# Combining the outputs of the first experts: one group of four in each quarter is summed by GpSimd, in operations over 512 columns, and the other three by VectorE

## The chip, the cores and the metric

The program runs on one core of a Trainium2 chip. The metric is the time of one execution on the device in microseconds; the figure for the kernel before is the median of three runs. The engines are TensorE (PE, its weight loads PEld), VectorE (DVE), ScalarE (ACT), GpSimd (POOL) and SyncE (SP), which here issues most transfers.

## The reference

Two layers, each a graph attention and then a mixture of experts, each added to x. What matters here is the end of the first mixture and the start of the second attention:

```python
out = jnp.zeros_like(x)
for ei in range(NUM_EXPERTS):                      # 4 experts
    g = jnp.where(topk_i == ei, w, 0.0).sum(-1)    # gate of each node
    hh = jax.nn.gelu(x @ W1[ei] + b1[ei], approximate=False)
    out = out + g[..., None] * (hh @ W2[ei] + b2[ei])
...
x = x + out
f = _layernorm(x)                                  # features of the next attention
s1 = f @ W1.T + b1
s2 = f @ W2.T
u, v = s1 @ Ww[0] + bw[0], s2 @ Ww[0]
```

There are 8192 nodes with 128 features. The next attention's result keeps half of the features f, which is why f itself is added to x as well.

## The kernel before

The 8192 nodes are 64 tiles of 128 nodes. `X[:, t, :]` holds the 128 features of tile t, so that a partition is a node of the tile. The stage in question is `combine_project`. Its inputs are the outputs of the four first experts for every node, not yet weighted, in DRAM (`y0`), and the gates `G[:, t, e]`. Four tiles make a group: 16 groups, 4 experts each. A group's outputs, 128 x 4 x 512 floats (1 MB), come into one of eight buffers `YB[g % 8]`; groups 0 to 7 are loaded ahead of the stage, at the end of the stage before (line 1546), and groups 8 to 15 by SyncE in `outputs` (line 2745), when the group that used the buffer is done.

The stage goes through four quarters of four groups (16 tiles). Each engine has its own program, written out in order, and the engines wait for each other by semaphores:

- VectorE, `combine(g)`: for each expert and each of four tiles one SCALAR_TENSOR_TENSOR over 128 columns, X = YB * gate + X, sixteen for a group (line 2852). Each expert's last one raises `added`, and the next expert waits for it.
- VectorE, `statistics(q)`: sixteen BN_STATS over a quarter's tiles and six small operations that give the variance (lines 2860 to 2868). `scales(q)`: the reciprocal of the root and the shift (2873, 2874), written after the first group of the next quarter. `add_rows(q)`: four operations X + F over 512 columns (2880), after the last group of the next quarter.
- ScalarE: for each quarter it copies two of the second layer's experts' weights, as TensorE has turned them, to `wrow` and sends them out (2813 to 2818), takes the root of the variance (2825), normalises sixteen tiles into F (2828) and copies what TensorE has transposed (2835).
- TensorE: turns the weights of two experts for each quarter (2770, 2772), transposes F (2794), and multiplies it for the scores (2778).
- SyncE: fetches the weights (2739, 2740) and groups 8 to 15 (2745), in one queue: the weights of experts 0 to 3, groups 8 to 11, the weights of experts 4 and 5, groups 12 to 15, the last weights.
- GpSimd: two memsets of `wrow` (2728), nothing else in this stage.

VectorE's order in the stage is

```python
for q in range(Q):
    for g in range(max(1, q * QG), (q + 1) * QG):
        combine(g)
        if q and g == q * QG:
            scales(q - 1)
    if q:
        add_rows(q - 1)
    statistics(q)
scales(Q - 1)
add_rows(Q - 1)
```

with `combine(0)` ahead of it. Two other places of the program are spoken of: in the first attention stage, GpSimd scatters records and copies 24 columns for each batch (line 900, in `scatter_records`), while VectorE multiplies attention weights over 1024 columns (line 1826).

Of the kernel before, what the change touches and what calls it, by code (L numbers as in the profile page):

```python
# [8 lines left out]
ALU = mybir.AluOpType  # L9
# [10 lines left out]
P = 128  # L20
# [2654 lines left out]
def combine_project(nc, ident, X, F, G, y, YB, y_in, w1, w2, w3, wts, row_w, dcol, low, levels, W1, b1, W2, Ww, bw):  # L2675


    T, D = X.shape[1], X.shape[2]
    NE = G.shape[2]
    GQ = BANK // P  # L2680
    NG = T // GQ
    NY = len(YB)
# [5 lines left out]
    QG, QT, QE = NG // Q, T // Q, NE1 // Q  # L2688
    NT = 3
    assert NG == 2 * NY and NE1 == 8 and GQ == 4  # L2690
    with Phase(nc, "cmb") as ph:
# [18 lines left out]
        TP = ph.psum("tp", [P, NT, BANK])  # L2710
        SC = ph.psum("sc", [P, BANK])
        MS = ph.psum("ms", [P, BANK])
        added, clear_ok, turned, w_copied = ph.sems("added", "clear_ok", "turned", "w_copied")
        raw_in = [ph.sem(f"raw_in{b}") for b in range(2)]
        w_out = [ph.sem(f"w_out{b}") for b in range(2)]
        p_in, rep_ok, c_ok, c_out, var_ok, sqrt_ok, rstd_ok, dve_step, f_ok, t_ok, t_out, d_ok = ph.sems(
# [4 lines left out]
        def quarter(q):  # L2721
            return slice(q * QT, (q + 1) * QT)

        with nc.Block() as block:
            @block.gpsimd
            def _(pool):
                for b in range(2):
                    ins = nc.gpsimd.memset(wrow[b][:], 0.0)
                ins.then_inc(clear_ok, 1)

            @block.sync
            def _(sp):
                def fetch(e):
                    b = e % 2
                    if e >= 2:
                        sp.wait_ge(turned, e - 1)
                    for s, w in enumerate((w1, w3)):
                        for k, (o, n) in enumerate(parts):
                            sp.dma_start(raw[b][0:n, s, k, :], w[e, o:o + n, :]).then_inc(raw_in[b], 16)
                    sp.dma_start(raw2[b][:], w2[e]).then_inc(raw_in[b], 16)  # L2740

                def outputs(some):
                    for g in some:
                        sp.wait_ge(added, (g - NY + 1) * NE)
                        sp.dma_start(YB[g % NY][:], y[1 + g * NE:1 + (g + 1) * NE].rearrange("e p c -> p e c")).then_inc(y_in[g % NY], 16)

                sp.dma_start(wcol[:], Ww.rearrange("o h -> h o")).then_inc(p_in, 16)
                sp.dma_start(W[:, 0, :], W1).then_inc(p_in, 16)
                sp.dma_start(W[:, 1, :], W2).then_inc(p_in, 16)
                sp.dma_start(bias[:, 0:1], b1.rearrange("(h o) -> h o", o=1)).then_inc(p_in, 16)  # L2750
                sp.dma_start(bias[:, 1:2], bw.rearrange("(o c) -> o c", o=1).to_broadcast([P, 1])).then_inc(p_in, 16)
                for e in range(4):
                    fetch(e)
                outputs(range(NY, NY + NY // 2))
                for e in range(4, 6):
                    fetch(e)
                outputs(range(NY + NY // 2, NG))
                for e in range(6, NE1):
                    fetch(e)
# [82 lines left out]
            def _(dve):  # L2842
                step = Chain(dve, dve_step)

                def combine(g):
                    dve.wait_ge(y_in[g % NY], 16 * (g // NY + 1))
                    for e in range(NE):
                        if e:
                            dve.wait_ge(added, g * NE + e)
                        for k in range(GQ):  # L2850
                            t = g * GQ + k
                            ins = nc.vector.scalar_tensor_tensor(out=X[:, t, :], in0=YB[g % NY][:, e, k * D:(k + 1) * D], scalar=G[:, t, e:e + 1],
                                                                 in1=X[:, t, :], op0=ALU.mult, op1=ALU.add)
                        ins.then_inc(added, 1)

                def statistics(q):
                    qs = quarter(q)
                    dve.wait_ge(added, (q + 1) * QG * NE)
                    for t in range(q * QT, (q + 1) * QT):
                        ins = nc.vector.bn_stats(st6[:, t, :], X[:, t, :])  # L2860
                    step(ins)
                    step(nc.vector.tensor_tensor(shift[:, qs], st6[:, qs, 1], st6[:, qs, 4], ALU.subtract))
                    step(nc.vector.tensor_tensor(shift[:, qs], shift[:, qs], shift[:, qs], ALU.mult))
                    step(nc.vector.tensor_tensor(var[:, qs], st6[:, qs, 2], st6[:, qs, 5], ALU.add))
                    step(nc.vector.scalar_tensor_tensor(out=var[:, qs], in0=shift[:, qs], scalar=D / 4.0, in1=var[:, qs], op0=ALU.mult, op1=ALU.add))
                    step(nc.vector.tensor_scalar(var[:, qs], var[:, qs], 1.0 / D, EPS, ALU.mult, ALU.add))
                    dve.sem_inc(var_ok, 1)
                    step(nc.vector.tensor_tensor(mean[:, qs], st6[:, qs, 1], st6[:, qs, 4], ALU.add))

                def scales(q):  # L2870
                    qs = quarter(q)
                    dve.wait_ge(sqrt_ok, q + 1)
                    step(nc.vector.reciprocal(rstd[:, qs], rstd[:, qs]))
                    step(nc.vector.scalar_tensor_tensor(out=shift[:, qs], in0=mean[:, qs], scalar=-0.5, in1=rstd[:, qs], op0=ALU.mult, op1=ALU.mult))
                    dve.sem_inc(rstd_ok, 1)

                def add_rows(q):
                    for g in range(q * QG, (q + 1) * QG):
                        dve.wait_ge(f_ok, g + 1)
                        nc.vector.tensor_tensor(X[:, 4 * g:4 * g + 4, :], X[:, 4 * g:4 * g + 4, :], F[:, 4 * g:4 * g + 4, :], ALU.add)  # L2880

                dve.wait_ge(p_in, 80)
                nc.vector.tensor_copy(wrep[:], wcol[:].to_broadcast([HID, P])).then_inc(rep_ok, 1)
                combine(0)
                dve.wait_ge(c_ok, 1)
                nc.vector.tensor_tensor(bias[:, 2:3], MS[:, 2:3], bias[:, 1:2], ALU.add)
                nc.vector.tensor_copy(c12[:], MS[:, 0:2]).then_inc(c_out, 1)
                for q in range(Q):
                    for g in range(max(1, q * QG), (q + 1) * QG):
                        combine(g)  # L2890
                        if q and g == q * QG:
                            scales(q - 1)
# [3 lines that stand above are left out]
# [113 lines left out]
```

## Time and profile before

| what | us |
|---|---|
| median of three runs (3286.57 to 3292.06) | 3290.14 |
| the profiled execution | 3290.39 |
| its span, first to last instruction | 3288.8 |
| VectorE busy in the span | 2273.6 (69%) |
| TensorE busy in the span | 2459.5 (75%) |
| GpSimd busy in the span | 1109.6 (34%) |
| line 2852 in all, 256 operations of 347 ns | 72.2 |

The profile is one execution as the hardware recorded it. Busy time is the sum of the instructions' own times, so an engine that works through the span in different stages can be the limit in one of them while its share over the whole is low. The stage here takes about 4% of the span, from 2244 to 2372 us. Consecutive operations of VectorE can overlap in the record by some tens of ns.

### The profile page before, as it was taken

How to read it: one execution, taken by the hardware profiler on the slowest of the kernel's cores; microseconds unless marked ns; L12 is line 12 of the kernel's file. 1: busy time of each engine (PE TensorE's matmuls, PEld its weight loads, DVE VectorE, ACT ScalarE, POOL GpSimd, SP SyncE). 2: the span in 40 equal slices, each digit the busy share in tenths (PEclk: the TensorE clock that was granted, in tenths of full speed). 3: DMA queues.
4: the chain of work that ended last, by engine and by line, in shares of the span. 5: the costliest groups of instructions: out<-in, count | busy, mean ns of one | idle time of the engine just before them, and what ended most of it. 6: DMA issues, size and time to landing. Idle time of an engine off the chain costs nothing. (4 is left out here: it accounts for less than half of the span.)

```text
span 3288.8 us, 54219 instructions
## 1 busy us (share of the span) xinstructions
PE 2459.5 (75%) x16366; PEld 1655.6 (50%) x16366; DVE 2273.6 (69%) x4140; ACT 1371.9 (42%) x2280; POOL 1109.6 (34%) x1035
## 2 busy tenths in 40 slices
PE   0352222499999999999559999742599999859994
PEld 0252112344444444444246777641488888736662
DVE  9999989788787887887765555678744444423333
ACT  6230100287787887887445555202421111112221
POOL 0000020477777710000007777720002222224442
PEclk9999999899999999999859999755599999979997
DMA  4999799455554453454222222206345555434446
GB/s 167 364 354 409 309 385 411 164 198 182 184 200 170 173 222 147 185 207 156 87 46 51 58 55 58 36 4 221 118 137 160 155 158 160 122 113 124 125 126 216
DMA packets 230746, 568.58 MB, mean 173 GB/s; under 512 B 52113, under 2 KB 93944, under 8 KB 221038
## 3 DMA queue, kind: packets, MB, share of 16 engines
q1 hardware_dynamic: 134678, 372.15, 32.7%
q10 hardware_dynamic: 64408, 168.00, 13.8%
q0 software_dynamic: 31552, 27.13, 3.9%
q8 instruction: 51, 0.84, 0.1%
q14 instruction: 57, 0.47, 0.0%
HBM read 443.12 MB, written 125.87 MB: 173 GB/s over the span
## 5 line engine op out<-in xcount | busy, mean ns | idle before, releaser
L1898 PE MATMUL at_out<-at_pt,top_H 128*128 128x512 f32 x2048 | 930.7, 601 | 29.9 <-ACT at_agg L1750 29.9
L1740 ACT ACTIVATE at_rl<-at_qrow,at_less,at_steep 128x512 f32<-128x512 f32 x1024 | 742.8, 802 | 81.3 <-DVE at_pt L1826 56.7
L1826 DVE SCALAR_TENSOR_TENSOR at_pt<-at_rl,at_turned 128x1024 f32<-128x1024 f32 x512 | 626.0, 1223 | 155.2 <-PE at_out L1898 84.8
L1898 PEld LDWEIGHTS at_out<-at_pt,top_H 128*128 128x128 f32 x2048 | 372.7, 190 | 433.3 <-issue 390.5
L2117 PE MATMUL at_out<-at_parts,at_a 128*128 128x258 f16 x4096 | 462.1, 274 | 11.4 <-ACT at_parts L2146 11.4
L2117 PEld LDWEIGHTS at_out<-at_parts,at_a 128*128 128x128 fp8e4 x4096 | 400.0, 98 | 65.6 <-issue 11.5
L907 POOL DMA_INDIRECT rec<-at_part x304 | 394.9, 1299 | 106.6 <-issue 88.9
L1169 POOL DMA_INDIRECT edges_GT<-tab,gat_RC x320 | 346.7, 1083 | 100.2 <-issue 91.7
L2065 POOL DMA_INDIRECT slots<-at_Y,at_dest x128 | 122.9, 960 | 399.3 <-DVEq L2291 363.3
L652 PE MATMUL pack_bp<-top_weights,sort_recs 128*128 128x8 bf16 x1696 | 76.0, 170 | 234.3 <-DMA sort_recs<-in_adj_dram 234.3
L2669 POOL DMA_INDIRECT y<-ex_YS,ex_to x156 | 153.4, 983 | 199.9 <-DVE ex_YS L2650 160.1
L2558 PE MATMUL ex_hp<-ex_XS,ex_WB 128*128 128x512 f32 (+1 forms) x472 | 217.1, 596 | 2.1 <-DMA ex_WB<-wts 2.1
L2629 DVE TENSOR_TENSOR ex_HH<-ex_SU,ex_hp 128x512 f32<-128x512 f32 (+1 forms) x118 | 80.9, 686 | 163.1 <-ACT ex_SU L2602 163.1
L652 PEld LDWEIGHTS pack_bp<-top_weights,sort_recs 128*128 128x128 fp8e4 x1696 | 61.9, 106 | 249.7 <-DMA sort_recs<-in_adj_dram 141.3
L1146 POOL IOTA edges_node_no<- 128x128 f32 x1 | 0.2, 238 | 551.1 <-POOLq L67 551.1
L2602 ACT ACTIVATE ex_SU<-ex_hp 128x512 f32<-128x512 f32 (+1 forms) x118 | 70.3, 596 | 235.2 <-PE ex_hp L2558 235.2
L1817 DVE TENSOR_SCALAR at_turned<-at_packed 128x512 uint16<-128x512 uint16 x520 | 148.0, 286 | 0.0
L1420 PE MATMUL edges_hp<-top_H,edges_up 128*128 x256 | 129.4, 630 | 19.7 <-ACT f_YB L1372 18.8
L1469 PE MATMUL edges_lk<-f_YB 128*128 128x64 bf16 x928 | 119.3, 301 | 28.4 <-DVE f_YB L925 28.4
L861 PE MATMUL bucket_bp<-top_weights,bucket_raw 128*128 128x8 bf16 x960 | 44.1, 170 | 127.2 <-DMA bucket_raw<-in_adj_dram 127.2
L397 POOL DMA_DIRECT2D packed_adj<-sort_recs x18 | 14.1, 782 | 369.7 <-ACT sort_recs L560 369.7
L1431 PEld LDWEIGHTS edges_yp<-edges_down,f_YB 128*128 128x128 f32 x1024 | 126.1, 194 | 13.7 <-issue 11.8
(549 smaller groups left out, 3564.4 us busy)
## 6 DMA issues: line engine op xcount, KB each, us to landing
sort_recs<-in_adj_dram SPq DMA_DIRECT2D x212, 512.0 KB, 8.9
at_adj<-in_adj_dram SPq DMA_DIRECT2D x192, 512.0 KB, 7.1
adjT<-at_turned ACTq DMA_DIRECT2D x64, 1024.0 KB
at_a<-adjT SPq DMA_DIRECT2D x128, 512.0 KB, 3.6
bucket_raw<-in_adj_dram ACTq DMA_DIRECT2D x120, 512.0 KB, 10.2
ex_WB<-wts SPq DMA_DIRECT2D x42, 533.0 KB, 3.7
y<-f_YB ACTq DMA_DIRECT2D x64, 256.0 KB, 2.1
f_YB<-y SPq DMA_DIRECT2D x16, 1024.0 KB, 10.3
```

Source lines behind the costliest of these rows:

```text
L652: ins = nc.tensor.matmul(BP[:, u % 2, o:o + WORDS // 4], raw_bits[s % NR][:, k * P:(k + 1) * P, 0], weights[:], start=True, stop=True)
L907: pool.indirect_dma_start(rec, bass.IndirectOffsetOnAxis(ap=part[h][:, c, 2:3], axis=0), part[h][:, c, 0:2], None, bounds_check=LAST, oob_ ...
L1169: pool.indirect_dma_start(GT[g][:, c, :], None, tab, bass.IndirectOffsetOnAxis(ap=RC[g][:, c, 1:2], axis=0)).then_inc(gt_in[g][j % 2], 16)
L1420: nc.tensor.matmul(HP[:, k, :], up[:, e, k * P:(k + 1) * P], XT[:, bass.ds(slab[0] * GQ, GQ), :], start=True, stop=True).then_inc(h_ok, 1)
L1431: ins = nc.tensor.matmul(YP[:, q * D:(q + 1) * D], HH[e % 2][k][:, q * P:(q + 1) * P], down[:, e, k, :], start=False, stop=(q == GQ - 1 an ...
L1740: ins = nc.scalar.activation(RL[v % NBUF][:, k, :], qrow[:], ACT.Relu, bias=less[:], scale=steep[:, u:u + 1])
L1817: ins = nc.vector.tensor_scalar(planes[m % 2][:, :, :, b, :], PK[:, m * JP:(m + 1) * JP, :].rearrange("p j (t w) -> p j t w", t=RT), b, 0x ...
L1826: nc.vector.scalar_tensor_tensor(out=PT[v % NBUF][:], in0=RL[v % NBUF][:], scalar=1.0, in1=AT[v // VP % 2][:, 2 * (v % VP):2 * (v % VP) + ...
L1898: ins = nc.tensor.matmul(OUT[:], H[:, u, :], PT[v % NBUF][:, k, :], start=(u == 0), stop=(u == T - 1))
L2117: ins = nc.tensor.matmul(OUT[:, g, x, 0:2 * D1], ones[c % NBUF][:, j, x * P:(x + 1) * P], parts[:, u].rearrange("p k d -> p (k d)"), start ...
L2558: ins = nc.tensor.matmul(HP[0:n, k, s, :], WB[b][:, w:w + n], XS[b][:], start=True, stop=True)
L2669: pool.indirect_dma_start(y, bass.IndirectOffsetOnAxis(ap=to[b][:, q:q + 1], axis=0), YS[b][:, q, :], None, bounds_check=2 * N - 1, oob_is ...
```

## The change

GpSimd sums the last group of each quarter: groups 3, 7, 11 and 15 (`BESIDE` is 3). For each expert it multiplies the group's 512 columns in place by the gates, which are spread over the 128 columns of a tile, and then adds the four products to X, one after the other: four multiplications and four additions of 128x512 floats for a group. Two new semaphores, `scaled_p` and `added_p`, count them. VectorE sums the other three groups as before, and its counts of `added` are renumbered (`by_dve`, `n`). The statistics of a quarter wait for both engines, and the loads of groups 11 and 15 wait for `added_p`.

```diff
--- before.py
+++ after.py
@@ -2710,7 +2710,8 @@
         TP = ph.psum("tp", [P, NT, BANK])
         SC = ph.psum("sc", [P, BANK])
         MS = ph.psum("ms", [P, BANK])
-        added, clear_ok, turned, w_copied = ph.sems("added", "clear_ok", "turned", "w_copied")
+        added, added_p, scaled_p, clear_ok, turned, w_copied = ph.sems("added", "added_p", "scaled_p", "clear_ok", "turned", "w_copied")
+        BESIDE = QG - 1
         raw_in = [ph.sem(f"raw_in{b}") for b in range(2)]
         w_out = [ph.sem(f"w_out{b}") for b in range(2)]
         p_in, rep_ok, c_ok, c_out, var_ok, sqrt_ok, rstd_ok, dve_step, f_ok, t_ok, t_out, d_ok = ph.sems(
@@ -2727,9 +2728,24 @@
                 for b in range(2):
                     ins = nc.gpsimd.memset(wrow[b][:], 0.0)
                 ins.then_inc(clear_ok, 1)
+                for n, g in enumerate(range(BESIDE, NG, QG)):
+                    pool.wait_ge(y_in[g % NY], 16 * (g // NY + 1))
+                    lines = X[:, g * GQ:(g + 1) * GQ, :]
+                    for e in range(NE):
+                        term = YB[g % NY][:, e, :].rearrange("p (k d) -> p k d", k=GQ)
+                        nc.gpsimd.tensor_tensor(term, term, G[:, g * GQ:(g + 1) * GQ, e:e + 1].to_broadcast([P, GQ, D]), ALU.mult).then_inc(scaled_p, 1)
+                    for e in range(NE):
+                        term = YB[g % NY][:, e, :].rearrange("p (k d) -> p k d", k=GQ)
+                        pool.wait_ge(scaled_p, n * NE + e + 1)
+                        if e:
+                            pool.wait_ge(added_p, n * NE + e)
+                        nc.gpsimd.tensor_tensor(lines, lines, term, ALU.add).then_inc(added_p, 1)
 
             @block.sync
             def _(sp):
+                def by_dve(g):
+                    return g // QG * (QG - 1) + g % QG + 1
+
                 def fetch(e):
                     b = e % 2
                     if e >= 2:
@@ -2741,7 +2757,10 @@
 
                 def outputs(some):
                     for g in some:
-                        sp.wait_ge(added, (g - NY + 1) * NE)
+                        if g % QG == BESIDE:
+                            sp.wait_ge(added_p, (g - NY + 1) // QG * NE)
+                        else:
+                            sp.wait_ge(added, by_dve(g - NY) * NE)
                         sp.dma_start(YB[g % NY][:], y[1 + g * NE:1 + (g + 1) * NE].rearrange("e p c -> p e c")).then_inc(y_in[g % NY], 16)
 
                 sp.dma_start(wcol[:], Ww.rearrange("o h -> h o")).then_inc(p_in, 16)
@@ -2843,10 +2862,11 @@
                 step = Chain(dve, dve_step)
 
                 def combine(g):
+                    n = g // QG * (QG - 1) + g % QG
                     dve.wait_ge(y_in[g % NY], 16 * (g // NY + 1))
                     for e in range(NE):
                         if e:
-                            dve.wait_ge(added, g * NE + e)
+                            dve.wait_ge(added, n * NE + e)
                         for k in range(GQ):
                             t = g * GQ + k
                             ins = nc.vector.scalar_tensor_tensor(out=X[:, t, :], in0=YB[g % NY][:, e, k * D:(k + 1) * D], scalar=G[:, t, e:e + 1],
@@ -2855,7 +2875,8 @@
 
                 def statistics(q):
                     qs = quarter(q)
-                    dve.wait_ge(added, (q + 1) * QG * NE)
+                    dve.wait_ge(added, (q + 1) * (QG - 1) * NE)
+                    dve.wait_ge(added_p, (q + 1) * NE)
                     for t in range(q * QT, (q + 1) * QT):
                         ins = nc.vector.bn_stats(st6[:, t, :], X[:, t, :])
                     step(ins)
@@ -2886,7 +2907,7 @@
                 nc.vector.tensor_tensor(bias[:, 2:3], MS[:, 2:3], bias[:, 1:2], ALU.add)
                 nc.vector.tensor_copy(c12[:], MS[:, 0:2]).then_inc(c_out, 1)
                 for q in range(Q):
-                    for g in range(max(1, q * QG), (q + 1) * QG):
+                    for g in range(max(1, q * QG), (q + 1) * QG - 1):
                         combine(g)
                         if q and g == q * QG:
                             scales(q - 1)
```

GpSimd's own program in this stage (cmb_wrow: the rows that the weights go out from; f_YB: the buffers YB; f_G: the gates; top_X: X), before:

```order
L66 ISA x3
L2725 UNCONDITIONAL_BRANCH
L2728 MEMSET cmb_wrow 128x1066 x2
L2724 UNCONDITIONAL_BRANCH
L66 ISA x2
```

and with the change:

```order
L66 ISA x3
L2726 UNCONDITIONAL_BRANCH
L2729 MEMSET cmb_wrow 128x1066 x2
L2736 TENSOR_TENSOR f_YB<-f_YB,f_G 128x512 x4
L2742 TENSOR_TENSOR top_X<-top_X,f_YB 128x512 x4
L2736 TENSOR_TENSOR f_YB<-f_YB,f_G 128x512 x4
L2742 TENSOR_TENSOR top_X<-top_X,f_YB 128x512 x4
L2736 TENSOR_TENSOR f_YB<-f_YB,f_G 128x512 x4
L2742 TENSOR_TENSOR top_X<-top_X,f_YB 128x512 x4
L2736 TENSOR_TENSOR f_YB<-f_YB,f_G 128x512 x4
L2742 TENSOR_TENSOR top_X<-top_X,f_YB 128x512 x4
L2725 UNCONDITIONAL_BRANCH
```

The memsets stay first; 32 operations stand behind them, four times four multiplications and four additions.

VectorE's program from the first quarter's groups 1 to 3 to the second quarter's adds (cmb_st: the statistics; cmb_small: mean, variance, root and shift; top_H: F), before:

```order
L2852 SCALAR_TENSOR_TENSOR top_X<-f_YB,f_G,top_X 128x128 x48
L2860 BN_STATS cmb_st<-top_X 128x6 x16
...
L2852 SCALAR_TENSOR_TENSOR top_X<-f_YB,f_G,top_X 128x128 x16
L2873 RECIPROCAL cmb_small<-cmb_small 128x16
L2874 SCALAR_TENSOR_TENSOR cmb_small<-cmb_small 128x16
L2852 SCALAR_TENSOR_TENSOR top_X<-f_YB,f_G,top_X 128x128 x48
L2880 TENSOR_TENSOR top_X<-top_X,top_H 128x512 x4
```

and with the change:

```order
L2872 SCALAR_TENSOR_TENSOR top_X<-f_YB,f_G,top_X 128x128 x32
L2881 BN_STATS cmb_st<-top_X 128x6 x16
...
L2872 SCALAR_TENSOR_TENSOR top_X<-f_YB,f_G,top_X 128x128 x16
L2894 RECIPROCAL cmb_small<-cmb_small 128x16
L2895 SCALAR_TENSOR_TENSOR cmb_small<-cmb_small 128x16
L2872 SCALAR_TENSOR_TENSOR top_X<-f_YB,f_G,top_X 128x128 x32
L2901 TENSOR_TENSOR top_X<-top_X,top_H 128x512 x4
```

Sixteen operations are gone ahead of each quarter's statistics; nothing else changes its place on VectorE. SyncE's transfers stand in the same order as before.

## Rows read from the trace of the kernel before

**Rows 1.** Windows: length, busy (count) per engine, granted clock, DMA share, GB/s

```profile
2248.70:2267.40 18.70, 5.49 (x24) 4.71 (x24) 18.24 (x68) 3.85 (x11) 0.00 (x0) 0.50 0.66 197
2272.00:2351.00 79.00, 41.36 (x190) 37.65 (x190) 75.38 (x278) 33.96 (x95) 0.00 (x0) 0.50 0.41 142
```

**Rows 2.** Timeline of VectorE: start, length, operation, count [idle before <- releaser]

```profile
2248.83 4.66 DVE L2852 SCALAR_TENSOR_TENSOR top_X<-f_YB,f_G,top_X 128x128 f32<-128x128 f32 x16
...
2253.54 13.80 DVE L2852 SCALAR_TENSOR_TENSOR top_X<-f_YB,f_G,top_X 128x128 f32<-128x128 f32 x48
2267.38 3.19 DVE L2860 BATCH_NORM_STATS2 cmb_st<-top_X 128x6 f32<-128x128 f32 x16
...
2272.01 4.67 DVE L2852 SCALAR_TENSOR_TENSOR top_X<-f_YB,f_G,top_X 128x128 f32<-128x128 f32 x16
2276.59 0.25 DVE L2873 RECIPROCAL cmb_small<-cmb_small 128x16 f32<-128x16 f32 x1
...
2290.92 2.49 DVE L2880 TENSOR_TENSOR top_X<-top_X,top_H 128x512 f32<-128x512 f32 x4
...
2328.47 0.25 DVE L2873 RECIPROCAL cmb_small<-cmb_small 128x16 f32<-128x16 f32 x1
...
2349.98 0.25 DVE L2873 RECIPROCAL cmb_small<-cmb_small 128x16 f32<-128x16 f32 x1 [0.19 <-ACT cmb_small L2825]
```

**Rows 3.** Line 2852: ns of one operation, least, median, most

```profile
L2852 DVE SCALAR_TENSOR_TENSOR top_X<-f_YB,f_G,top_X x256: 341/346/353, 2248.8 to 2342.5; 128x128 f32<-128x128 f32 x128
```

**Rows 4.** Timeline of ScalarE in the stage

```profile
2271.73 0.22 ACT L2825 ACTIVATE cmb_small<-cmb_small 128x16 f32<-128x16 f32 x1 [9.46 <-DVEq L2867]
...
2329.02 6.27 ACT L2828 ACTIVATE top_H<-top_X,cmb_small 128x128 f32<-128x128 f32 x16 [5.08 <-DVEq L2875]
...
2349.66 0.21 ACT L2825 ACTIVATE cmb_small<-cmb_small 128x16 f32<-128x16 f32 x1 [0.41 <-DVEq L2867]
```

**Rows 5.** GpSimd: its timeline; groups by line: busy, mean ns, idle

```profile
2243.98 1.91 POOL L2728 MEMSET cmb_wrow<- 128x1066 f32 x2 [78.93 <-POOLq L67]
...
L2728 POOL MEMSET cmb_wrow<- 128x1066 f32 x2 | 1.9, 986 | 78.9 <-POOLq L67 78.9
...
L2052 POOL MEMSET at_zero<- 128x520 f32 x1 | 0.5, 532 | 0.1
...
L387 POOL TENSOR_SCALAR_AFFINE_SELECT sort_tri<-sort_ones 128x128 f32<-128x128 f32 x1 | 0.3, 315 | 0.1
L2043 POOL TENSOR_SCALAR_AFFINE_SELECT at_upto<-at_less 128x128 f32<-128x128 f32 x1 | 0.3, 293 | 0.1
```

**Rows 6.** Lines 900 and 1826, ns; timeline of both engines at 700 us

```profile
L900 POOL COPY at_part<-at_ahead x38: 201/704/1225, 611.3 to 1148.8; 128x24 int32<-128x24 int32 x38
...
L1826 DVE SCALAR_TENSOR_TENSOR at_pt<-at_rl,at_turned x512: 1205/1225/1307, 640.2 to 1602.0; 128x1024 f32<-128x1024 f32 x171
...
700.07 1.23 DVE L1826 SCALAR_TENSOR_TENSOR at_pt<-at_rl,at_turned 128x1024 f32<-128x1024 f32 x1 [0.29 <-PE at_out L1898]
...
700.43 0.92 POOL L900 COPY at_part<-at_ahead 128x24 int32<-128x24 int32 x1
...
701.21 0.29 DVE L1817 TENSOR_SCALAR at_turned<-at_packed 128x512 uint16<-128x512 uint16 x1
```

**Rows 7.** SP's queue: the loads of YB; page, section 6: KB, us to landing

```profile
2218.74 13.13 SPq L1546 DMA_DIRECT2D f_YB<-y  x8
...
2262.81 4.93 SPq L2745 DMA_DIRECT2D f_YB<-y  x4
...
2299.57 2.70 SPq L2745 DMA_DIRECT2D f_YB<-y  x4
...
f_YB<-y SPq DMA_DIRECT2D x16, 1024.0 KB, 10.3
```

**Rows 8.** Groups of VectorE with two inputs, by line

```profile
L2880 DVE TENSOR_TENSOR top_X<-top_X,top_H 128x512 f32<-128x512 f32 x16 | 10.2, 686 | 4.3 <-ACT top_H L2828 4.3
...
L2659 DVE TENSOR_TENSOR top_X<-top_X,top_H 128x2048 f32<-128x2048 f32 x4 | 9.2, 2292 | 16.2 <-DMA ex_Z<-y 16.2
```

## The prediction

> **What bounds the kernel now.** I began with the timeline of VectorE around the changed lines, because the program's chain of waits, followed back from its end, covers only the last stage. The stage that combines the experts runs from 2244 to 2372 us. In its windows VectorE is busy 18.24 of 18.70 us and then 75.38 of 79.00 us, while GpSimd does nothing (0.00) after its two memsets [rows 1, 5]. The timeline of VectorE shows the pattern of a quarter: four groups of sixteen SCALAR_TENSOR_TENSOR, then (from the second quarter on) four adds of F, then the sixteen BN_STATS, with no idle time noted before any of them [rows 2]. A group takes 4.58 us: the first starts at 2248.83 and the next operation at 2253.41. That is 0.286 us for each of its sixteen operations, though one alone lasts 346 ns [rows 2, 3]; consecutive ones overlap by 0.06 us.
>
> The reciprocals mark the quarters, since ScalarE may normalise a quarter right after one. The first starts at 2276.59, the third at 2328.47, the fourth at 2349.98 [rows 2]. A middle quarter is thus (2328.47 - 2276.59) / 2 = 25.94 us long, but the last only 21.51 us, as no group of a next quarter stands in it. The timeline of ScalarE says what that 21.5 us is: ScalarE begins its sixteen normalisations at 2329.02, copies for TensorE, turns weights and reaches the square root of the last quarter at 2349.66; VectorE's reciprocal then waits 0.19 us for that root [rows 2, 4]. So the chain of ScalarE and TensorE needs 21.5 us for a quarter, whatever VectorE does. VectorE has 4.4 us more work than that in the middle quarters and nothing more in the last one.
>
> **What the change takes away.** VectorE loses sixteen operations in each quarter, 4.58 us. In the first quarter nothing else is near (ScalarE is long done with its weights), so 4.58 us come off. In the two middle quarters 25.94 falls to the floor of 21.5: 4.4 us each. In the last quarter the floor holds already, so nothing comes off. If GpSimd's work were free, that would be 4.58 + 2 x 4.4 = 13.4 us.
>
> **What it adds.** GpSimd gets, for groups 3, 7, 11 and 15, four multiplications and four additions over 128x512 floats each: 32 operations, two inputs each. No such operation is in the trace, so I bound it. Memsets of 520 and 1066 columns take 532 and 986 ns, so a column costs 0.83 ns and an operation 0.10 us besides [rows 5]. The two AFFINE_SELECT, which read one input, take 315 and 293 ns for 128 columns, so 1.6 ns a column [rows 5]. With 512 columns that is 0.92 us if a second input costs nothing, and 1.32 us if it costs as much as the first (0.78 ns a column more). I take 1.1 us, between them, the middle, because nothing in the rows says how far a second input hides behind the first. The waits of GpSimd on its own results cost little: the chained memsets show 0.1 us of idle time [rows 5].
>
> The page GPSIMD Engine Reference of the Trainium skill, section Elementwise, gives 4497 ns for an addition over 2048 columns on GpSimd and 2293 ns on VectorE. VectorE's half agrees with this trace, 2292 ns [rows 8]. A quarter of 4497 is 1.12 us; by the ratio of 1.96 and VectorE's own 686 ns for 512 columns [rows 8] it would be an estimated 1.34 us, and the sum below would then be about 24 us instead of 17.6.
>
> **Whether the two engines can work side by side.** This decides the sign, and one place in the trace shows it. In the first attention stage GpSimd copies 24 columns, 38 times, beside VectorE's long SCALAR_TENSOR_TENSOR over 1024 columns. Such a copy can last 0.20 us, but the median is 0.70 and the longest 1.23, the length of VectorE's operation [rows 6]. In the rows quoted VectorE's operation runs from 700.07 to 701.30; the copy starts at 700.43 and ends at 701.35 [rows 6]. In 33 of the 38 the copy took 0.35 us or more, and in the timelines it ends about 0.05 us after a two-input operation of VectorE. So a GpSimd operation that reads SBUF stands still while VectorE reads two tensors from SBUF. The combining operations are of just that kind (YB and X), and so are the adds of F. The copy was let in at the end of the one operation although VectorE's next had already begun at 701.21 [rows 6]. I therefore expect turns: after each operation of VectorE a waiting GpSimd operation gets in, and VectorE then stands still for its whole length.
>
> That VectorE is held up by GpSimd is not shown: its operation over 1024 columns never lasts more than 1307 ns against a median of 1225 [rows 6], but nothing that GpSimd read there was long. The bounds are therefore 0 and a whole GpSimd operation for each one that meets VectorE's work. I take the upper end, by the nearest row, the copy.
>
> The page SBUF — State Buffer of the Trainium skill, section Who interferes with whom, says that VectorE with two inputs in SBUF and a reading GpSimd exclude each other, and that whichever comes first holds the port for its whole instruction. The copies agree with it in the one direction; by it the sum is the one that follows, without it the gain of 13.4 us.
>
> **The sum.** Groups 0 to 7 are loaded before the stage (eight transfers from 2218.74), so GpSimd starts group 3 as soon as its memsets end, at 2245.9, and goes on with group 7 [rows 5, 7]. Until VectorE starts at 2248.83 it has 2.9 us, enough for 2.5 operations. The other 13.5 of these 16 meet VectorE's first quarter. Group 11 comes with the next four transfers (2262.81), later by as much as the first quarter is; its eight operations meet the second quarter. Group 15 comes with the transfers of 2299.57 [rows 7], likewise later, in the third quarter, where some 2.5 of its eight fall beside BN_STATS (3.2 us, one input) and cost nothing. So 13.5 + 8 + 5.5 = 27 operations hold VectorE up, each for 1.1 us and the 0.06 us of lost overlap: 31.3 us. Less 4.58 us in three quarters (13.7; with VectorE longer than the floor, the whole group counts), and in the last quarter the saving goes to the floor. That leaves 17.6 us: 3290.4 + 17.6 = **3308 us**. The profiled execution took 3290.39 us, 0.25 us above the median of the three runs, so no correction is needed. With 0.92 us an operation the sum is 27 x 0.98 - 13.7 = +12.7, with 1.32 us it is +23.5; the own range of this case is 3303 to 3314.
>
> Other edits cost nothing: SP's wait for `added_p` before the loads of groups 11 and 15, with the weights of later experts queued behind, is met before the wait for group 2 or 6 that stands ahead of it, because GpSimd starts earlier and runs ahead. These loads land 10.3 us after their issue at the median [rows 7], and the sums are wanted only at the end of the quarter. VectorE's wait for `added_p` in the statistics is over for the same reason. The late first group delays the weights' first turn by as much, but ScalarE, which copies them, waited 9.46 us for the first variance anyway [rows 4].
>
> **Rivals.** *VectorE always first.* Its operations overlap each other, so it may never let the port go within a group. Then GpSimd works only beside BN_STATS and the small operations, 4.6 us in each quarter (2267.38 to 2272.01), and VectorE waits for the rest at the statistics: 5.4 operations in the first quarter (5.9 us), 4 in each later one (4.4 us), the last hidden by the floor. 5.9 + 2 x 4.4 - 13.7 = +1 us, 3291; between the bounds of the price -4 to +7. For it: the overlap. Against it: the copy came in although the next operation had begun.
>
> *No hindrance of VectorE.* If GpSimd's reads slip in between VectorE's without stopping it, the 13.4 us are gained: 3277. GpSimd's 8 operations a quarter take 9 to 11 us, half of 21.5, so it would keep up. For it: no operation of VectorE in the attention stage was visibly held up, beside the 38 copies. Against it: the exclusion of the copies has no reason to be one-sided. It decides once the hold is under 13.4 / 27 = 0.5 us an operation.
>
> **Chances.** Turns 0.61, VectorE first 0.23, no hindrance 0.16. A measurement of this kernel can tell 0.2%, 6.6 us, from no change. Turns are slower by more than that but for a price under 0.7 us (0.02); VectorE first is mostly within it (0.18; slower 0.05). So faster 0.16, same 0.20, slower 0.64. The range takes turns up to 1.32 us and VectorE first down to -4: 3287 to 3314; left out are no hindrance and a dearer operation.
>
> **What would show it.** Right: SCALAR_TENSOR_TENSOR of the first quarter over a microsecond apart while GpSimd's groups 3 and 7 run, GpSimd's operations at 1.1 us or more, the first reciprocal near 2288, and the last quarter again near 21.5. Wrong: the 346 ns unchanged beside GpSimd (then the first reciprocal is at 2272), or GpSimd's operations stretched to whole groups and VectorE waiting for `added_p`.

## The result and the profile after

The change made the kernel slower by less than forecast: 3294.82 us (median of 20 runs, 3293.34 to 3299.13) against 3290.09 us of the kernel before beside it (20 runs), a ratio of 1.0017 with an interval of 1.001 to 1.0023. That is +4.7 us where +17.6 was forecast, and 0.17%, under the 0.2% that the prediction took as its bound. The profiled execution took 3295.18 us with a span of 3293.6, against 3290.39 and 3288.8 before, at a mean granted clock of 0.916 against 0.917.

The sum has two parts. The stage that combines the experts, from SyncE's first transfer of the stage to the first transfer of the next one, became 9.4 us longer (128.66 before, 138.06 after). The rest of the program became 4.7 us shorter, although the change does not touch it. Each part is read on its own below.

**The stage.** The timeline of VectorE after, as [rows 2] (the fourth of these rows ends the first quarter, the last one the fourth):

```profile
2245.54 15.57 DVE L2872 SCALAR_TENSOR_TENSOR top_X<-f_YB,f_G,top_X 128x128 f32<-128x128 f32 x16
...
2261.16 10.11 DVE L2872 SCALAR_TENSOR_TENSOR top_X<-f_YB,f_G,top_X 128x128 f32<-128x128 f32 x32
2271.31 3.19 DVE L2881 BATCH_NORM_STATS2 cmb_st<-top_X 128x6 f32<-128x128 f32 x16
...
2280.52 0.25 DVE L2894 RECIPROCAL cmb_small<-cmb_small 128x16 f32<-128x16 f32 x1
...
2281.12 16.21 DVE L2872 SCALAR_TENSOR_TENSOR top_X<-f_YB,f_G,top_X 128x128 f32<-128x128 f32 x32
...
2303.10 0.17 DVE L2884 TENSOR_TENSOR cmb_small<-cmb_small 128x16 f32<-128x16 f32 x1
...
2308.86 0.25 DVE L2894 RECIPROCAL cmb_small<-cmb_small 128x16 f32<-128x16 f32 x1
...
2309.46 9.24 DVE L2872 SCALAR_TENSOR_TENSOR top_X<-f_YB,f_G,top_X 128x128 f32<-128x128 f32 x32
2318.62 2.49 DVE L2901 TENSOR_TENSOR top_X<-top_X,top_H 128x512 f32<-128x512 f32 x4
2321.03 3.19 DVE L2881 BATCH_NORM_STATS2 cmb_st<-top_X 128x6 f32<-128x128 f32 x16
2324.25 0.83 DVE L2883 TENSOR_TENSOR cmb_small<-cmb_st 128x16 f32<-128x16 f32 x1
2325.11 1.19 DVE L2884 TENSOR_TENSOR cmb_small<-cmb_small 128x16 f32<-128x16 f32 x1
...
2326.55 1.15 DVE L2886 SCALAR_TENSOR_TENSOR cmb_small<-cmb_small 128x16 f32<-128x16 f32 x1
...
2328.06 1.06 DVE L2889 TENSOR_TENSOR cmb_small<-cmb_st 128x16 f32<-128x16 f32 x1
2329.15 5.67 DVE L2872 SCALAR_TENSOR_TENSOR top_X<-f_YB,f_G,top_X 128x128 f32<-128x128 f32 x16
2334.74 0.25 DVE L2894 RECIPROCAL cmb_small<-cmb_small 128x16 f32<-128x16 f32 x1
...
2356.26 0.25 DVE L2894 RECIPROCAL cmb_small<-cmb_small 128x16 f32<-128x16 f32 x1 [4.76 <-ACT cmb_small L2844]
```

and the timeline of GpSimd beside it:

```profile
2240.60 1.91 POOL L2729 MEMSET cmb_wrow<- 128x1066 f32 x2 [78.94 <-POOLq L67]
2242.48 4.06 POOL L2736 TENSOR_TENSOR f_YB<-f_YB,f_G 128x512 f32<-128x512 f32 x4
2246.50 5.78 POOL L2742 TENSOR_TENSOR top_X<-top_X,f_YB 128x512 f32<-128x512 f32 x4
2252.24 4.25 POOL L2736 TENSOR_TENSOR f_YB<-f_YB,f_G 128x512 f32<-128x512 f32 x4
2256.45 5.79 POOL L2742 TENSOR_TENSOR top_X<-top_X,f_YB 128x512 f32<-128x512 f32 x4
2285.05 4.27 POOL L2736 TENSOR_TENSOR f_YB<-f_YB,f_G 128x512 f32<-128x512 f32 x4 [22.82 <-DMA f_YB<-y]
2289.29 5.94 POOL L2742 TENSOR_TENSOR top_X<-top_X,f_YB 128x512 f32<-128x512 f32 x4
2319.34 5.69 POOL L2736 TENSOR_TENSOR f_YB<-f_YB,f_G 128x512 f32<-128x512 f32 x4 [24.11 <-DMA f_YB<-y]
2325.00 5.63 POOL L2742 TENSOR_TENSOR top_X<-top_X,f_YB 128x512 f32<-128x512 f32 x4
```

Lay the two over each other. While GpSimd works on groups 3 and 7, VectorE's first sixteen operations take 15.57 us, where sixteen take 4.67 undisturbed; the moment GpSimd ends (2262.24) the rate is back, so that the next 32 take 10.11, only 0.87 more than the undisturbed 9.24 of 2309.46. Group 11 does the same to the second quarter: 16.21 for 32. Group 15 comes late, at 2319.34, beside the adds of F, the BN_STATS and the small operations. The adds and the BN_STATS keep their 2.49 and 3.19 us; the small operations, which took 0.17 to 0.19 us in the quarter before (2303.10 is one), take up to 1.19.

Lengths of single operations after (least, median, most, in ns), to be held against [rows 3]:

```profile
L2872 DVE SCALAR_TENSOR_TENSOR top_X<-f_YB,f_G,top_X x192: 338/347/1370, 2245.5 to 2344.2; 128x128 f32<-128x128 f32 x192
...
L2736 POOL TENSOR_TENSOR f_YB<-f_YB,f_G x16: 1041/1088/2678, 2242.5 to 2324.0; 128x512 f32<-128x512 f32 x16
...
L2742 POOL TENSOR_TENSOR top_X<-top_X,f_YB x16: 1261/1349/1407, 2246.5 to 2329.2; 128x512 f32<-128x512 f32 x16
```

The most of VectorE's operation, 1370 ns, is within 21 ns of GpSimd's median addition, 1349: the small operation takes on the length of the long one that it meets.

What VectorE lost by quarter, against undisturbed rows, less the 4.58 us of the group that it no longer sums: first 15.57 - 4.67 + 10.11 - 9.24 = 11.8, so +7.2; second 16.21 - 9.24 = 7.0, so +2.4; third 3.5 us in four small operations and 5.67 - 4.67 = 1.0, so -0.1. In the fourth the reciprocal waits 4.76 us for ScalarE, and the quarter takes 2356.26 - 2334.74 = 21.52 us, as before. The reciprocals, counted from the stage's start, say the same without any sum:

| | first | second | third | fourth | stage |
|---|---|---|---|---|---|
| before | 32.61 | 58.55 | 84.49 | 106.00 | 128.66 |
| after | 39.92 | 68.26 | 94.14 | 115.66 | 138.06 |
| quarter longer by | 7.3 | 2.4 | -0.1 | 0 | 9.4 |

**The rest.** Of the 4.7 us, 4.4 are in the stage of the edges, which ends 25 us ahead of the combination: from GpSimd's first operation in it to SyncE's first transfer of the next stage it lasts 502.7 us before and 498.3 after. (In these two executions the program was also 1.0 us longer ahead of that stage and 1.2 us shorter behind the combination.) GpSimd's 320 gathers take most of the stage: they are busy for 346.7 us before and 342.3 after, and the idle time between them is 100.2 us in both. Single gathers before, and after:

```profile
L1169 POOL DMA_INDIRECT edges_GT<-tab,gat_RC x320: 947/952/2860, 1721.1 to 2163.7; - x160
```

```profile
L1169 POOL DMA_INDIRECT edges_GT<-tab,gat_RC x320: 940/945/2914, 1722.1 to 2160.3; - x160
```

From the first to the last start they take 442.6 us before and 438.2 after. No line of this stage is changed. The experiments return to it.

### The profile page after: what moved, and what is told of

It reads as the page before. It is cut to its first block and busy times, and to the rows that moved or that the text cites. A ratio compares the mean times of both kernels' runs of the same rounds, so it can differ in the third digit from the quotient of the medians.

```text
span 3293.6 us, 54203 instructions
## 1 busy us (share of the span) xinstructions
PE 2459.2 (75%) x16366; PEld 1657.7 (50%) x16366; DVE 2278.9 (69%) x4076; ACT 1372.0 (42%) x2280; POOL 1140.9 (35%) x1067
## 3 DMA queue, kind: packets, MB, share of 16 engines
q1 hardware_dynamic: 134678, 372.15, 32.7%
## 5 line engine op out<-in xcount | busy, mean ns | idle before, releaser
L1169 POOL DMA_INDIRECT edges_GT<-tab,gat_RC x320 | 342.3, 1070 | 100.2 <-issue 85.8
```

What stands on the lines that cost most here:

```text
L1169: pool.indirect_dma_start(GT[g][:, c, :], None, tab, bass.IndirectOffsetOnAxis(ap=RC[g][:, c, 1:2], axis=0)).then_inc(gt_in[g][j % 2], 16)
```

## The experiments

The times are medians, and the ratios, with their 95% intervals, are to the kernel before on the same chip. "Stage" and "reciprocals" are counted as in the table above.

**The two kernels once more** (no edit), to learn what repeats.

> The kernel before, unchanged, to see how far its stages vary. The profiles of before and after differ by +9.4 us in the combining stage, but the executions only by 4.7 us: 3.4 us were gained ahead of the stage, in the gathers of the edges, and 1.2 us behind it. If that gain is chance, the start of the combining stage moves by some us between two profiles of the same kernel (2241 to 2245). If the change gives it systematically, this profile starts the stage within 0.5 us of 2244.0, as the first one did. The stage itself, 128.7 us, should repeat within 0.5 us in either case.

> The changed kernel again. Stage 138.1 us, within 0.5 us, by every theory. If the gain ahead of the stage is systematic, the stage starts within 0.5 us of 2240.6; if it is chance, anywhere from 2239 to 2245. The ratio should fall within 1.0010 to 1.0028; the stage alone would make it 1.0028.

The kernel before took 3290.61 us (0.9997, 0.9988 to 1.0006), stage 128.51, gathers 952 ns at the median. The changed one took 3295.74 (1.0016, 1.0007 to 1.0025), stage 138.06, gathers 944. Both parts repeat: the stage within 0.15 us, the median gather within 1 ns, and the stage of the edges takes 503.6 and 498.3 us. So they belong to the program and not to the execution, as far as two executions of each can show. The start of the combining stage in the kernel before, 2245.19, missed what was expected of a systematic gain (within 0.5 us of 2244.0): the parts ahead of it vary by more than a microsecond.

**GpSimd only writes.** Its 32 operations become memsets of about the same length, at the same places and with the same semaphores, into the group's own buffer; groups 3, 7, 11 and 15 are thus left out of the sum.

```
-  nc.gpsimd.tensor_tensor(term, term, G[...].to_broadcast(...), ALU.mult).then_inc(scaled_p, 1)
+  pool.wait_ge(scaled_p, n * NE + e)
+  nc.gpsimd.memset(YB[g % NY][:, 0:2, :], 0.0).then_inc(scaled_p, 1)
...
-  nc.gpsimd.tensor_tensor(lines, lines, term, ALU.add).then_inc(added_p, 1)
+  nc.gpsimd.memset(YB[g % NY][:, 0:3, :], 0.0).then_inc(added_p, 1)
```

> GpSimd's 32 operations are replaced by memsets of the group's own buffer, over 1024 and 1536 columns (some 0.95 and 1.38 us, about as long as the multiplications and additions), with the same waits; the four groups' sums are left out. Theory of the shared reads: GpSimd reads nothing, so VectorE's operations keep 346 ns, the first reciprocal comes 4.6 us earlier than in the kernel before, counted from the start of the stage (28.0 us), and the stage takes 128.7 - 13.4 = 115.3 us, ratio 0.9955 to 0.9965. Rival, that any work of GpSimd hinders VectorE (writes, instructions, semaphores): as the changed kernel, stage 136 to 138 us, ratio 1.001 to 1.003.

3274.51 us (0.9954, 0.994 to 0.9968), stage 114.7. Timelines of VectorE and of GpSimd in this kernel:

```profile
2247.12 4.66 DVE L2871 SCALAR_TENSOR_TENSOR top_X<-f_YB,f_G,top_X 128x128 f32<-128x128 f32 x16
2251.83 9.23 DVE L2871 SCALAR_TENSOR_TENSOR top_X<-f_YB,f_G,top_X 128x128 f32<-128x128 f32 x32
```

```profile
2248.32 5.86 POOL L2741 MEMSET f_YB<- 128x1536 f32 x4
2254.13 3.98 POOL L2736 MEMSET f_YB<- 128x1024 f32 x4
```

GpSimd is about as busy as in the changed kernel (37.2 us of memsets against 39.7) and VectorE loses nothing. So it is GpSimd's reading that holds VectorE, not its being busy, its writing of YB or its semaphores. The memsets also do no arithmetic and do not write X, which no run separates on this side; but the copies of [rows 6], which VectorE held up, do no arithmetic either. The quarters (27.88, then 21.45, 21.45, 21.53 us) are also what the prediction wanted for work that costs nothing: 4.7 us less in the first, the floor in all the others, 14.0 us less in the stage where 13.4 was worked out.

The page SBUF — State Buffer of the Trainium skill, section Who interferes with whom, says that VectorE with two inputs contends with a GpSimd instruction that reads SBUF and not with one that only writes it. This pair of kernels agrees (+9.4 and -14.0 us), and so do the BN_STATS with their one input, 3.19 us beside GpSimd and without it.

**The same work in operations over 128 columns.** 128 operations in place of 32:

```
-  nc.gpsimd.tensor_tensor(lines, lines, term, ALU.add).then_inc(added_p, 1)
+  for k in range(0, GQ, 1):
+      ...
+      ins = nc.gpsimd.tensor_tensor(X[:, t:t + 1, :], X[:, t:t + 1, :], term, ALU.add)
+  ins.then_inc(added_p, 1)
```

and the multiplication likewise.

> GpSimd works over 128 columns instead of 512: 128 operations instead of 32, the same sums. Theory of turns (one or two operations of VectorE get in for each of GpSimd): at 0.35 to 0.45 us for each of GpSimd's and 0.29 us of VectorE's work let in beside it, each costs VectorE 0.06 to 0.16 us instead of 0.9; some 104 of 128 meet it, 6 to 17 us, less 13.7: the stage takes 121 to 132 us, ratio 0.9975 to 1.001, better than the change. Rival, that VectorE loses GpSimd's whole time plus its own start each time: 104 x 0.4 = 42 us, less 13.7: stage over 150 us, ratio over 1.006.

3288.75 us (0.9994, 0.9985 to 1.0003), stage 130.3, reciprocals 35.56, 62.13, 86.40, 107.91. Groups by line of this kernel (busy us, mean ns):

```profile
L2878 DVE SCALAR_TENSOR_TENSOR top_X<-f_YB,f_G,top_X 128x128 f32<-128x128 f32 x192 | 69.2, 422 | 1.8
L2747 POOL TENSOR_TENSOR top_X<-top_X,f_YB 128x128 f32<-128x128 f32 x64 | 29.6, 491 | 2.0 <-POOL top_X L2747 0.5
L2738 POOL TENSOR_TENSOR f_YB<-f_YB,f_G 128x128 f32<-128x128 f32 x64 | 25.1, 427 | 29.7 <-DMA f_YB<-y 29.7
```

Cutting GpSimd's work into four times as many operations takes 7.8 of the 9.4 us away. GpSimd needs more time for a group (6.09 + 7.82 us for group 3 against 4.06 + 5.78), and VectorE loses less, because it gets in at every seam: by an estimate from these rows, one operation of 0.286 us in a turn of 0.41 to 0.46 us, which loses 0.12 to 0.17, instead of one in 1.05.

**Group 15 back on VectorE**, with 512 columns and with 128:

```
-  for n, g in enumerate(range(BESIDE, NG, QG)):
+  for n, g in enumerate(range(BESIDE, NG - QG, QG)):
```

(and VectorE's counts and group loop accordingly).

> The changed kernel, but VectorE sums group 15 as well, so that GpSimd has groups 3, 7 and 11 only. Theory: in the last quarter the chain of ScalarE and TensorE sets 21.5 us whether VectorE sums three groups or four, and group 15's work on GpSimd held VectorE up by 4.5 us in the third quarter; so the third quarter goes from 25.9 to the floor of 21.5, the last stays at 21.5, and the stage takes 133.7 us instead of 138.1, ratio 0.9996 to 1.0010. Rival, that group 15 is free on GpSimd (the third quarter is set by something else): stage 138 us or, with the group back on VectorE's path, 142.

> cols128 with group 15 back on VectorE, as in three_512. Theory: the first two quarters as in cols128 (35.6 and 26.6 us), the third and the last at the floor of 21.5: stage 127.6 us, ratio 0.9978 to 0.9994. Rival as for three_512: stage 130 us or more.

With 512 columns 3293.01 us (1.0008, 0.9999 to 1.0017), stage 133.63; with 128 columns 3285.4 (0.9983, 0.9974 to 0.9992), stage 127.41. The last group on GpSimd gave nothing back, as the last quarter stands at ScalarE's floor, and cost 138.06 - 133.63 = 4.4 us in the third quarter. The second kernel has the lowest median of those that compute the whole sum, but of its 5.3 us by the medians only 1.25 are in the stage; the stage of the edges is 3.5 us shorter again (499.3 us, gathers of 947 ns).

**GpSimd multiplies with one tensor input**, over 128 columns, with all four groups and with three:

```
-  nc.gpsimd.tensor_tensor(term, term, G[...].to_broadcast(...), ALU.mult).then_inc(scaled_p, 1)
+  for k in range(GQ):
+      ...
+      ins = nc.gpsimd.tensor_scalar(part, part, G[:, t, e:e + 1], None, ALU.mult)
+  ins.then_inc(scaled_p, 1)
```

> As cols128, but GpSimd multiplies with TENSOR_SCALAR (one input from SBUF and one gate for each partition) instead of TENSOR_TENSOR with a spread gate. Theory of the shared reads: a multiplication then reads half as much, and VectorE's pace beside it falls from 0.41 us towards its own 0.29; the additions stay at 0.46 us. The first quarter loses 2 to 3 us less than in cols128 (35.6 us to the first reciprocal becomes 32.5 to 33.5), the second 1.5 to 2 less; stage 125 to 127.5 us, ratio 0.9970 to 0.9990. Rival, that each GpSimd operation costs the same whatever it reads: stage 130 us as cols128, ratio 0.9985 to 1.0003.

> pool_ts with group 15 back on VectorE. Theory: the first two quarters as in pool_ts (35.6 and 25.1 us), the third goes from 22.3 to the floor of 21.5, the last from 21.6 to 21.5; stage 126.1 us instead of 127.0, ratio 0.9978 to 0.9996. The rest of the program is not foreseen to better than 3 us, as the time of the gathers of the edges has changed with each of the kernels.

3287.11 us (0.9987, 0.9978 to 0.9996), stage 127.04, and 3286.51 (0.9988, 0.9979 to 0.9997), stage 124.92. The stage of the first is as expected, its first quarter is not: 35.63 where 32.5 to 33.5 was expected. Groups by line of this kernel, and VectorE's operation just ahead of its first group:

```profile
L2877 DVE SCALAR_TENSOR_TENSOR top_X<-f_YB,f_G,top_X 128x128 f32<-128x128 f32 x192 | 66.5, 407 | 1.8
L2738 POOL TENSOR_SCALAR f_YB<-f_YB,f_G 128x128 f32<-128x128 f32 x64 | 41.3, 664 | 17.2 <-DMA f_YB<-y 17.2
...
2249.96 0.28 DVE L2909 COPY cmb_wrep<-cmb_wcol 128x128 f32<-128x128 f32 x1 [6.90 <-DMA cmb_bias<-in_L_gnn_bw_dram]
```

A multiplication takes 664 ns against 427 with two tensors. About two of VectorE's operations get in for each, but GpSimd's groups grow long and run on through the whole first quarter: up to its reciprocal VectorE's sums lose 6.4 us, where they lost 7.5 over 128 columns with two tensors. That gain of 1 us does not show in the reciprocal, because VectorE began later: it waited 6.90 us for a transfer that it waited 5.90 for in that kernel, and its first group starts 5.8 us into the stage instead of 4.8. With three groups the first quarter did fall, to 32.7, where 35.6 was by then expected. Of these 2.9 us 1.0 is the start, which came 4.7 us into the stage; 1.7 of the other 1.9 came back in the second quarter, which took 26.8 instead of 25.1: lost time slid from the one into the other. This is the shortest stage of those that compute the whole sum, 3.7 us under the kernel before.

**VectorE in long operations too.** Its three groups in multiplications and additions over 512 columns. One theory (A) was that a dense run of VectorE's long operations keeps GpSimd out, as the multiplication of 2678 ns above seems to show, which began at 2319.34 and stood through the last three adds of F; the other (B) that they take turns at every seam.

```
-  ins = nc.vector.scalar_tensor_tensor(out=X[:, t, :], in0=YB[...], scalar=G[:, t, e:e + 1], in1=X[:, t, :], ...)
+  nc.vector.tensor_tensor(term, term, G[...].to_broadcast(...), ALU.mult).then_inc(scaled_v, 1)
...
+  nc.vector.tensor_tensor(lines, lines, term, ALU.add).then_inc(added, 1)
```

> The changed kernel, but VectorE sums its groups as GpSimd does: four multiplications in place and four additions over 512 columns, instead of sixteen fused operations over 128. The same sums. In after, a multiplication of GpSimd that came during VectorE's four adds of F (512 columns each, back to back, 2.49 us) lasted 2.68 us, and the adds were not slowed. Theory A: it is VectorE's unbroken run of long operations that keeps GpSimd out, so here a GpSimd operation that meets VectorE's four multiplications lasts 2 us or more and VectorE's multiplications keep 0.69 us; the additions, which wait for each other, leave gaps in which GpSimd gets in. Theory B: turns at every seam whatever the length; then GpSimd's operations keep 1.05 and 1.35 us plus one of VectorE's 0.6 at the most, and VectorE's operations beside them last 1.3 us or more.

3303.51 us in one run, stage 146.98. Single operations of GpSimd, and of VectorE, in this kernel:

```profile
L2737 POOL TENSOR_TENSOR f_YB<-f_YB,f_G x16: 1041/1490/1595, 2241.4 to 2328.3; 128x512 f32<-128x512 f32 x16
```

```profile
L2871 DVE TENSOR_TENSOR f_YB<-f_YB,f_G x48: 682/685/1774, 2244.5 to 2350.4; 128x512 f32<-128x512 f32 x48
```

Theory A falls: GpSimd's multiplication grows from 1.04 us to a median of 1.49 and at most 1.60, never by several of VectorE's operations, and VectorE's grows from 0.69 to at most 1.77. They take turns. The one multiplication of 2678 ns in the changed kernel, which three adds of F kept out, stays unexplained.

**What moves the gathers.** The kernel before with something small added at the end of GpSimd's two memsets, which has no part in the computation: a memset over 16 columns and an addition over 8, the same with a multiplication by a constant, or 32 memsets over 16 columns.

```
+  nc.gpsimd.memset(spare[:], 0.0).then_inc(tiny_ok, 1)
+  pool.wait_ge(tiny_ok, 1)
+  nc.gpsimd.tensor_tensor(spare[:, 0:8], spare[:, 8:16], spare[:, 8:16], ALU.add)
```

> The kernel before, with one memset of 16 columns and one TENSOR_TENSOR over 8 columns added to GpSimd's program in the combining stage. In the four profiles so far with a TENSOR_TENSOR or without one on GpSimd, the median gather of the edges (line 1169) lasted 945 ns in after, 944 in after_again and 945 in cols128, but 952 in before, before_again and writes_only. If the mere presence of a GpSimd TENSOR_TENSOR in the program does that, this kernel has 945 ns too, the gathers' stage is about 3.6 us shorter (438 us from the first gather to the last instead of 442), the combining stage stays at 128.6 us, and the ratio is 0.9984 to 0.9995. If it comes from anything else in the changed kernel (two more semaphores, more instructions, other positions), the gathers stay at 952 ns and the ratio is 0.9993 to 1.0007.

> tiny_tt with a TENSOR_SCALAR over 8 columns in place of the TENSOR_TENSOR. In tiny_tt the median gather of the edges went from 952 to 947 ns; in pool_ts, which holds both functions, it is 955. If the set of functions that GpSimd's program uses sets this time, it is neither 952 nor 947 here (pool_ts: 955 or more); if not, it stays at 952, as in writes_only. The combining stage stays at 128.6 us.

> The kernel before, with 32 more memsets of 16 columns on GpSimd in the combining stage: as many more instructions as the change has, and no new function. If the number of instructions moves the gathers, their median is not 952 ns (945 as in after); if the set of functions does, it stays at 952. The combining stage stays within 0.5 us of 128.6.

The first took 3287.34 us (0.9989, 0.998 to 0.9998) with the stage unchanged (128.59) and gathers of 947 ns; the others took 3283.6 and 3290.71 in one run each. Their gathers:

```profile
L1169 POOL DMA_INDIRECT edges_GT<-tab,gat_RC x320: 940/945/2898, 1718.0 to 2157.0; - x160
```

```profile
L1169 POOL DMA_INDIRECT edges_GT<-tab,gat_RC x320: 951/955/2846, 1721.3 to 2162.8; - x160
```

Both medians lie off 952 ns, but not where a theory put them: 945 where the kinds of functions would have made it 955 or more, and 955 where the number of instructions would have made it 945. The kind of function does not settle it alone (kernels whose GpSimd adds nothing but memsets have 952 and 955 ns), nor does the number of instructions (32 added operations give 945 in the changed kernel and 952 in the one that only writes). What is shown is that an edit far behind the gathers, even one that does nothing, goes with a median gather that is shorter by up to 8 ns or longer by 3, and that this repeated for the two programs that were profiled twice. The medians less the stage go the same way, 3156.8 to 3159.4 us in the six results in rounds with 944 to 947 ns and 3159.8 to 3162.1 in the five with 952 to 955, but these ranges nearly touch, and the median gather is not all of it: with 947 ns the first of these kernels took 502.6 us for the stage of the edges, as long as the kernel before. Why stays open.

## Why the prediction was wrong

**What takes the time: right in kind.** A reading GpSimd and VectorE with two inputs take turns, and VectorE stands for GpSimd's operation. [Rows 6] showed one direction, a copy that stood for VectorE; I took the other from it. The profile after shows that other direction, and the memsets show that it goes with the reading.

By the page SBUF — State Buffer of the Trainium skill, section SBUF: two separate sides, whichever of the two starts first has the shared ports for its whole instruction. The traces agree in both directions, but not in the length: four multiplications of GpSimd went by in 4.02 us almost alone (2242.48 to 2246.50) and in 4.21 beside VectorE (2252.24 to 2256.45), so a turn of one multiplication and one operation of VectorE takes 1.05 us, where the two one after the other would take 1.0 + 0.286 = 1.29. And one multiplication stood through three adds without being let in between them.

**The hold per operation: the step that failed.** I charged VectorE 1.1 + 0.06 = 1.16 us for each of 27 operations, 31.3 us. Measured: 11.8 us for the 13 operations that met the first quarter, 7.0 for the eight of group 11, 4.5 for group 15: 23.3 us. The price of the GpSimd operation was not the mistake: 1.05 us for a multiplication and 1.35 for an addition have a mean of 1.2, above my 1.1 and within its bounds. The mistake is that I let VectorE do nothing in GpSimd's turn: by my words it "stands still for its whole length". The window by stretch of VectorE's operation (length, busy and count of operations that touch the stretch) for group 7's multiplications and its additions:

```profile
2252.24:2256.45 4.21, 4.17 (x5) 0.50 0.00 0
2256.45:2262.24 5.79, 5.70 (x7) 0.50 0.00 0
```

With the one that reaches over the edge taken off, four operations of VectorE got in for four multiplications, and six for four additions. An operation of VectorE that gets in is one that would have cost 0.286 us anyway [rows 2, 3]. So a turn costs its pace less the work that gets through: 4.21 / 4 - 0.286 = 0.77 us for a multiplication, 5.79 / 4 - 1.5 x 0.286 = 1.0 for an addition, 0.9 at the mean. That is the measured 23.3 us over 26 operations as well. How VectorE's operation fits into a turn hardly longer than GpSimd's own is not shown; the records have only the starts and ends of operations. With 0.9 for 1.16 my own sum over 27 operations would have been 24.3 - 13.7 = +10.6, where the stage shows +9.4.

**Where the operations fall: nearly right.** Thirteen, not 13.5, met the first quarter, all eight of group 11 the second. Of group 15's eight, three cost nothing, where I had 2.5: one stood through three adds of F without stopping them, two ran beside BN_STATS. The other five each held one operation (four small ones and one of the next group), for 4.5 us against the 6.4 that I had for this quarter. So 26 operations held VectorE up, not 27.

**What is taken away and the floor: right.** 4.58 us of work are gone in each quarter, and the last takes 21.52 us, with 4.76 of waiting for ScalarE's root. The kernel whose GpSimd only writes has the gain that I worked out, 14.0 us for 13.4.

**Everything else costs nothing: right in the stage, wrong in the program.** No wait for GpSimd shows on VectorE or in front of the weights. But I took the rest of the program as fixed, and it became 4.7 us shorter. Of the 12.9 us between forecast and result, 8.2 are in the stage (8.0 the hold, the rest behind the last reciprocal) and 4.7 outside it, nearly all in the stretch of the gathers.

**The rivals.** VectorE first gave 3291, nearer to the total than my 3308, and is wrong all the same: it wanted VectorE undisturbed within a group, and VectorE took 0.97 us an operation there, with no wait for GpSimd at the statistics. No hindrance falls with the same rows. The range 3287 to 3314 holds 3294.82 by luck: its lower part stood there for VectorE first, which these rows refute, and the shorter gathers helped, for with the stage's 9.4 us alone the total would be 3299.5, below the 3303 from which my own case ran. Of my signs, the first reciprocal was named near 2288, some 44 us into the stage; it came at 39.92. Operations over a microsecond apart were nearly right (0.97 at the mean), GpSimd's at 1.1 us or more right for the additions alone.

## What to carry to other kernels

Before work is given to GpSimd beside VectorE, look at what both read: here VectorE's operations with two inputs took turns with GpSimd's reading ones, and the small operation paid for the long one. The cost of a turn is its length less the VectorE work that gets through in it, so long operations on GpSimd are dear (0.9 us for one over 512 columns, 0.5 to 0.7 by the estimate above for four over 128). Work goes where the engine relieved is the bound: in a quarter at another engine's floor nothing comes back, while its operations still hold someone up. And a difference of 0.1% to 0.2% between two builds is first to be found in the stage that was edited; here half of the loss there was covered by a stage that no edit touched.

## What was not expected of the hardware

- The length of GpSimd's gathers differs from program to program (944 to 955 ns at the median, and 438.1 to 442.6 us from the first of the 320 to the last) and repeated in the two programs that were profiled twice, with no edit near them. The cause is open.
- GpSimd's multiplication over 128 columns by one number per partition took 664 ns at the mean, the one with two tensors 427.
- One multiplication of GpSimd took 2678 ns beside three of VectorE's adds over 512 columns, though in the kernel with long operations on both engines no multiplication took more than 1595.
